# Self-attention in a fused three-block kernel: value projections in free banks, and VectorE's squares, rotation, sums and low weights at other places

**Trace summary.** One profiled execution on the slowest core, in us unless ns is written; L12 is line 12 of the kernel. 1 busy time (PEld: TensorE's weight loads), 2 busy tenths in 40 slices (PEclk: granted clock), 3 DMA queues, 4 the chain that ended last, 5 costly groups with the idle time before them and its releaser, 6 DMA issues.

```text
span 1221.3 us, 32858 instructions
## 1 busy us (share of the span) xinstructions
PE 1192.2 (98%) x12316; PEld 943.4 (77%) x12316; DVE 770.7 (63%) x1839; ACT 624.6 (51%) x1234; POOL 587.4 (48%) x317
## 2 busy tenths in 40 slices
PE   7999999999999999999999999989999988999998
PEld 6877777777777777777777777878888877888786
DVE  4256756666666666765775664567778889637513
ACT  6456656566566556655665656631322247334231
POOL 6922443524425334244253359356666754664561
PEclk9999999999999999999999999999999999999999
DMA  7145555455455555555555542200001112232231
GB/s 286 36 136 136 149 140 159 125 136 152 129 143 138 132 146 135 131 147 135 141 137 138 154 126 81 65 10 19 20 19 24 37 33 83 93 101 84 88 136 70
DMA packets 87885, 132.71 MB, mean 109 GB/s; under 512 B 20369, under 2 KB 24721, under 8 KB 87825
## 3 DMA queue, kind: packets, MB, share of 16 engines
q1 hardware_dynamic: 81632, 123.22, 36.0%
q10 hardware_dynamic: 6192, 8.66, 2.9%
HBM read 61.28 MB, written 4.19 MB: 54 GB/s over the span
## 4 chain that ended last, share of the span: by engine, by line
PE 91%; DVE 4%; issue 2%; ACT 1%; POOL 1%; DMA 1%; SPq 0%; POOLq 0%; DVEq 0%; ACTq 0%
PE psum L218 43%; PE psum L2190 7%; PE psum L1826 7%; PE psum L1132 6%; PE psum L236 5%; PE psum L247 5%; PE psum L292 4%; PE psum L1121 3%; PE psum L874 3%; PE psum L1152 3%; PE psum L1208 1%; PE psum L1165 1%; DMA tok<-in_x 1%; PE psum L278 1%; PE psum L1145 1%
## 5 line engine op out<-in xcount | busy, mean ns | idle before, releaser
L417 DVE CUSTOM_DVE_ANT_0 prob<-psum,mbias 128x512 f32<-128x512 f32 x256 | 165.4, 684 | 202.5 <-PE psum L236 199.1
L335 ACT ACTIVATE prob<-prob,nmx 128x512 f32<-128x512 f32 x256 | 182.7, 714 | 102.1 <-DVE nmx L417 71.2
L341 ACT ACTIVATE prob<-prob,rinv 128x512 f32<-128x512 f32 x256 | 176.3, 712 | 0.0
L440 DVE STREAM_TRANSPOSE blocks<-prob 128x512 f32<-128x512 f32 x240 | 163.2, 699 | 12.5 <-ACT prob L341 12.5
L595 POOL TENSOR_SCALAR ctx_a<-ctx_r 128x1536 fp32r<-128x1536 f32 x16 | 65.5, 4094 | 212.8 <-DMA ctx_r<-in_ctx 180.1
L595 POOL TENSOR_SCALAR ctx_b<-ctx_r 128x1536 fp32r<-128x1536 f32 x16 | 65.5, 4092 | 190.5 <-PE psum L218 150.3
L366 ACT ACTIVATE V<-psum 128x512 f32<-128x512 f32 x120 | 71.7, 598 | 166.0 <-PE psum L218 166.0
L218 PE MATMUL psum<-ctx_b,wk_h 128*128 128x512 f32 x384 | 127.3, 398 | 0.0
L218 PE MATMUL psum<-ctx_a,wk_h 128*128 128x512 f32 x384 | 126.7, 398 | 0.0
L218 PE MATMUL psum<-wv_h,ctx_b 128*128 128x512 f32 x384 | 124.8, 391 | 0.2 <-DVE K L432 0.2
L218 PE MATMUL psum<-wv_h,ctx_a 128*128 128x512 f32 x384 | 124.2, 390 | 0.2 <-DVE K L432 0.2
(11 more groups left out here) (249 smaller groups left out, 2848.0 us busy)
## 6 DMA issues: line engine op xcount, KB each, us to landing
turned<-blocks SPq DMA_DIRECT2D x840, 64.0 KB
ctx_r<-in_ctx SPq DMA_DIRECT2D x32, 768.0 KB
w_r<-in_L_ffn_W SPq DMA_DIRECT2D x64, 256.0 KB, 2.8
turned<-blocks ACTq DMA_DIRECT2D x120, 64.0 KB
xres<-in_x SPq DMA_DIRECT2D x16, 256.0 KB
pX<-squares SPq DMA_DIRECT2D x52, 64.0 KB, 2.0
out<-tok SPq DMA_DIRECT2D x13, 256.0 KB, 3.1
tok<-in_x SPq DMA_DIRECT2D x3, 1024.0 KB, 11.8
```

The lines of the kernel that those rows point to most:

```text
L335: act.activation(prob[:, r, :], prob[:, r, :], ACT.Exp, bias=nmx[:, r:r + 1], scale=-1.0, accum_out=rsum[:, r:r + 1]).then_inc(s_ex, 1)
L341: act.activation(prob[:, r, :], prob[:, r, :], ACT.Copy, scale=rinv[:, r:r + 1]).then_inc(s_pn, 1)
L417: dve.tensor_tensor_reduce(prob[:, r, :], S_bank[r], mbias[:, b, :], 1.0, 3.0e38, ALU.add, ALU.min, nmx[:, r:r + 1]).then_inc(s_mx, 1)
L440: dve.transpose(blocks[q % 2][:, :, r, :, :].rearrange("p g k n -> p k g n"), prob[:, r, :].rearrange("p (k g n) -> p k g n", g=4, n=HD)). ...
```

**Starting point.**

| what | value |
|---|---|
| time, median of 3 | 1224.96 us |
| the profiled execution's own time | 1223.1 us |
| its span | 1221.3 us |
| PE busy | 1192.2 us (98%) |
| DVE busy | 770.7 us (63%) |
| ACT busy | 624.6 us (51%) |
| POOL busy | 587.4 us (48%) |
| chain that ended last, share of PE | 91% |
| self-attention steps, PE | about 799 to 1029 us of the span |

**Computes.**

```python
x = x + _L0_xattn_ref(_layernorm(x), ctx_768, mask_BxS2_bf1, Wq, Wk, Wv, Wo)
x = x + _L0_attn_ref(_layernorm(x), wq, wk, wv, wo)
x = x + _L0_ffn_ref(_layernorm(x), w_router, W1, b1, W2, b2)

def _L0_attn_ref(x, wq, wk, wv, wo):        # x: 32 x 64 x 512, 16 heads
    q, k, v = heads(x @ wq), heads(x @ wk), heads(x @ wv)
    q, k = _rope(q, 10000.0), _rope(k, 10000.0)
    scores = where(causal, einsum('hbqd,hbkd->hbqk', q, k) * scale, -inf)
    o = einsum('hbqk,hbkd->hbqd', softmax(scores), v)
    return merge(o) @ wo
```

**Modification.** The values of tiles 0 and 1 go to bank 1 and those of tile 2 to bank 2 (tile 0 was there before), so that their projections wait for other readers, and the projection of step 2 into bank 2 waits for the copy of tile 2's values. In step 1 VectorE does the squares of tile 0 first, and the low parts of the output weights at the end instead of in step 2. In step 13 (G - 3) the router's dot products come after rotation, mask and maximum, and ScalarE's exponential of tile 13 comes in step 14, behind the copies of values and outputs. In the last step the sum of tile 14 comes ahead of the mask of tile 15.

```diff
+        def values_bank(t):
+            return (1, 1, 2, 3)[t] if isinstance(t, int) and t < 3 else 3
...
 def pe3(pe, t, ph):
...
                 at_least(pe, s3_x, t - 2)
+                if isinstance(t, int) and t == 2:
+                    pe.wait_ge(s3_v, t + 1)
                 project_pair(pe, bank[2], pair, w_h, w_l, (0, 1)).then_inc(s3_Q, 1)
...
-            pe.wait_ge(s3_rk, min(2 * t + 6, 2 * G) if isinstance(t, int) else 2 * t + 6)
-            project_values(pe, bank[3], ph + 1).then_inc(s3_V, 1)
+            if isinstance(t, int) and t == 1:
+                pe.wait_ge(s3_rq, 2 * t + 6)
+            elif not (isinstance(t, int) and t == 0):
+                pe.wait_ge(s3_rk, min(2 * t + 6, 2 * G) if isinstance(t, int) else 2 * t + 6)
+            if isinstance(t, int) and t == 0:
+                pe.wait_ge(s3_v, 1)
+            project_values(pe, bank[values_bank(t + 1)], ph + 1).then_inc(s3_V, 1)
             if has(t - 1):
-                pe.wait_ge(s3_v, t)
+                pe.wait_ge(s3_v, t + 1 if isinstance(t, int) and t == 1 else t)
...
 def act3(act, t, ph):
...
-                copy(v_s[:, par, :], bank[1 if isinstance(t, int) and t == 0 else 3]).then_inc(s3_v, 1)
+                copy(v_s[:, par, :], bank[values_bank(t)]).then_inc(s3_v, 1)
...
             if isinstance(t, int) and t == G - 2:
+                act_exponential(act, t - 1, 1 - par)
                 split_high(act, 0, 0)
...
-            if has(t) and not (isinstance(t, int) and t == G - 2):
+            if has(t) and not (isinstance(t, int) and t >= G - 3):
                 act_exponential(act, t, par)
...
 def dve3(dve, t, ph):
...
+            if scores_sooner and has(t - 1):
+                dve_squares(dve, t - 1, 1 - par)
             if units(t):
                 rotate_low(dve, t)
             if scores_sooner:
                 dve_masked(dve, t, par)
                 dve_max3(dve, t, par)
-            if has(t - 1):
+            elif has(t - 1):
                 dve_squares(dve, t - 1, 1 - par)
-            if isinstance(t, int) and t == 1:
-                shifts(dve, slice(G - 2, G), 2)
-            if isinstance(t, int) and t == 2:
-                dve.wait_ge(s3_wa, 1)
-                dve.tensor_tensor(ow_l[:], ow_r[:], ow_h[:].bitcast(F32), ALU.subtract).then_inc(s3_wd, 1)
-            if isinstance(t, int) and t == G - 3:
-                dve.wait_ge(s4_c, 16 * 7)
-                for n in range(CH - 1):
-                    dve_dot(dve, n)
             if has(t + 4):
                 dve_x(dve, t + 4, ph, bank[0])
             if units(t):
                 rotate_high(dve, t)
             if not scores_sooner:
                 dve_masked(dve, t, par)
                 dve_max3(dve, t, par)
+            if isinstance(t, int) and t == 1:
+                shifts(dve, slice(G - 2, G), 2)
+            if isinstance(t, int) and t == G - 3:
+                dve.wait_ge(s4_c, 16 * 7)
+                for n in range(CH - 1):
+                    dve_dot(dve, n)
...
                 dve_sum(dve, t, par)
+            if isinstance(t, int) and t == 1:
+                dve.wait_ge(s3_wa, 1)
+                dve.tensor_tensor(ow_l[:], ow_r[:], ow_h[:].bitcast(F32), ALU.subtract).then_inc(s3_wd, 1)
...
 def dve_end(dve):
...
+            dve_sum(dve, LAST - 1, 1 - PAR)
             dve_masked(dve, LAST, PAR)
-            dve_sum(dve, LAST - 1, 1 - PAR)
             dve_o(dve, LAST - 2, PAR)
```

**Effect.** New time over old: 0.9936, so faster.

The changed kernel takes 1217.14 us (median of 4 runs, 1216.27 to 1217.64) against 1224.77 us of the kernel before on the same chip: a ratio of 0.9936, 95% interval 0.9919 to 0.9953, so 7.6 us less. The profiled execution took 1217.64 us with a span of 1215.9 us.

A forecast was written before the change was run, and what follows sets the result against it. The prediction took TensorE to bound the whole kernel. First steps 5.2 + 1.2 + 1.0 - 2.0 - 0.5, about 5 us, and last steps 1.8 us gave about 7 us less: 1218.0 us, range 1215.0 to 1221.2.

The forecast's parts named there:

- The main cause: Self-attention: TensorE bounds the kernel and waits only in the first and last steps, so gains there move the end.
- The early waits for bank 3: First steps, value projections of tiles 1 and 2: other banks remove two waits for rotations, about 5.2 us.
- The low output weights: First steps: doing the low weights earlier should remove the 1.0 us wait before the first output projection.
- The wait that comes back: Step 2's projection waits for the copy of tile 2's values, behind tile 1's exponential: TensorE stands about 2 us.
- The clock: First steps, TensorE: 1.2 us of slow matmuls behind the old wait goes, 0.5 us behind the new one returns.
- The end: Last steps: shorter waits for the mask, divided probabilities and tile 15's values, counted as 1.8 us.
- the exponential's new place: Last steps: behind the copy of tile 12's outputs it removes VectorE's 1.82 us wait, TensorE's 1.6 us mask wait.
- The total: Whole kernel: about 7 us less, 1218.0 us; chances 0.92 faster, 0.05 within 0.2%, 0.03 slower.
- The way to the other side: Wait for tile 2's copy grows to all freed, clock stays low, router's dots delay the end: about 1226 us.
- The squares' new place: Step 1, VectorE: squares moved ahead of the mask make tile 1's exponential end some 0.8 us later, near 821.7.

**Why the prediction was right.**

The forecast was 1218.0 us (1215.0 to 1221.2), about 5 us from the first steps of the self-attention and 1.8 us from the last; measured were 1217.14 us.

**The main cause.** TensorE waited for no other engine in the loop's steps, only in the first and last ones, and the change takes waits away there that nothing later absorbs. With the edits of the first steps alone the kernel took 1219.85 us against 1224.50 us, with those of the last steps alone 1221.38 us; 4.65 and 3.12 us add up to 7.8 us, against the 7.6 us of the whole change. In the traces each half shortens only its own stretch: from the scores of tile 0 to those of tile 13 it took 182.1 us before, 178.1 us with the first steps' edits alone and 181.9 us with the last steps' alone; from there to the end 237.2, 237.1 and 234.7 us. The whole change has 177.7 and 234.7 us.

**The early waits for bank 3: right.** The values of tiles 1 and 2 waited 1.43 and 3.81 us for rotations out of that bank. Both waits are gone. With the banks alone changed and VectorE's work at its old places, the first stretch was already 2.8 us shorter (182.1 to 179.35 us).

**The low output weights: right.** The 1.0 us ahead of the first output projection (which began at 835.22 us before, when VectorE had ended the subtraction for these weights at 835.12 us) is gone, and came back when that subtraction was put back into step 2.

**The wait that comes back: right in kind, 2.43 us instead of 2.** The projection of step 2 waits for the copy of tile 2's values, because that copy stands behind the exponential of tile 1 on ScalarE. With that exponential moved behind the copy the wait fell to 0.84 us and the kernel took 1215.37 us.

**The clock: mis-sized.** The prediction took off 1.2 us for slow matmuls behind the old wait, and put back only 0.5 us for the new one. The granted clock shows that the whole cost came back. Below are rows of the view of windows, TensorE alone (stretch, length, busy time and instructions, granted clock, DMA share, GB/s), for the kernel before, the changed one, and the one with the copy ahead of the exponential:

```profile
817.98:821.98 4.00, 0.21 (x1) 1.00 0.24 57
821.98:825.98 4.00, 4.00 (x14) 0.66 0.04 8
825.98:829.98 4.00, 4.00 (x90) 0.92 0.02 4
```

```profile
819.46:823.46 4.00, 1.81 (x69) 1.00 0.00 1
823.46:827.46 4.00, 3.76 (x22) 0.67 0.01 4
827.46:831.46 4.00, 4.00 (x32) 0.90 0.00 0
```

```profile
818.39:822.39 4.00, 3.16 (x81) 1.00 0.00 1
822.39:826.39 4.00, 3.14 (x27) 1.00 0.02 4
```

Behind 3.81 us of standing, and behind 2.43 us as well, a part of the next 8 us runs at 1.2 GHz instead of 2.4 GHz. Before, six matmuls of 512 columns were 0.43 us apart and not 0.23 us, 1.2 us in all; after, fifteen of 256 columns are 0.21 us apart and not 0.12 us, 1.4 us in all. So the clock gave nothing. The Trainium skill, "TensorE: Matmul & The Clock Gate", section "What's actually happening", says that the gate that follows the engine's activity passes half or all of the clock and nothing in between. The spacings agree: within the slow stretch they are uniform, near twice the others (0.43 to 0.23, 0.21 to 0.12), and the 0.66 is an average over both.

Summed up for the first steps: 1.43 + 3.81 + 0.98 us of waits and 1.2 us of clock removed, 2.43 us and 1.4 us brought in, 3.6 us by these rows. The traces show 4.4 us. Counted from scores to scores it is 1.71 us from tile 0 to 1, 1.58 us from 1 to 2, 1.05 us from 2 to 3, and 0.1 us behind that, which is within the spread between executions (0.2 to 0.4 us between kernels that do the same in that stretch). So most of the other 0.8 us stands right at the removed waits: each took 0.1 to 0.2 us more from start to start than its listed length, the matmuls behind it began more slowly, and the product behind the slow values also ran partly slow (0.99 us to the next start, and 0.79 us a step later).

**The end: under-sized, 2.5 instead of 1.8 us.** The prediction named 1.6 us for the mask of tile 14, 0.6 us for the divided probabilities and 0.3 us for a value projection, 2.5 us together, and counted 1.8 us without saying what it took off. The 1.82 us for which VectorE waited behind ScalarE's exponential are gone, and TensorE's 1.55 us ahead of the router's diagonal with them. Of the 2.34 us for the divided probabilities of tile 14, 0.20 us are left, but the gather before them now waits 1.34 us for the mask of tile 15, which stands behind the sum, and the second diagonal 0.34 us: 0.46 us net, where 0.6 us was forecast. The values of tile 14 have lost their 0.30 us, and those of tile 15 now wait 0.22 us for an update of the tokens. These waits add up to 2.1 us; the rest lies in gaps that the view of waits does not list.

That the exponential's new place took VectorE's wait away, as the prediction has it, is not shown, because the edits of the last steps ran only together. The later place of the router's dot products is a rival: with it GpSimd's subtraction of tile 13, for which the exponential waits, ended 6.7 us after that tile's scores and not 9.5 us (987.90 against 993.64 us in the traces). At its old place the exponential would then have held the copies up by about 0.2 us (an estimate from these rows: it could run from about 988.0 to 989.0 us, and the first copy began at 988.75 us).

**The total: near, partly by luck.** The clock and the returning wait took 1.3 us more than forecast; the gaps at the removed waits and the last steps gave about as much more. The way to the other side, a returning wait that grows to all that was freed, came in part only: 2.43 us, with 1.4 us of slow matmuls behind it.

**The squares' new place: worth 0.6 us, though the prediction saw only its cost.** It had them delay mask and exponential by 0.8 us. With squares, shifts and low weights back at their old places TensorE waited 2.15 us for the transfers of the squares instead, and the first stretch was 1.65 us longer than in the changed kernel: 0.64 us of it between the scores of tiles 1 and 2, where the squares act, and 1.05 us between those of tiles 2 and 3, where the low weights act.

**What to carry to other kernels.**

Where the bottleneck engine waits for nothing in the loop, look at the unrolled ends: a PSUM bank that is free there took a write-after-read wait (a matmul waiting until its bank has been read) away whole, and the gain was still there at the end. Follow what the bottleneck engine will then reach first: here a copy behind another instruction on an in-order engine and four transfers decided how much of 6.2 us of waits was kept. Price a wait with the slow matmuls that may follow it, on both sides of the sum, and read from the trace whether they do: the shortened wait of 2.43 us still had 1.4 us of them behind it, as the one of 3.81 us had 1.2 us, while a wait of 2.34 us in the last steps of the kernel before had none.

**What the runs showed of the hardware.**

- The length of a wait alone did not decide whether TensorE's granted clock fell. It fell behind 3.81 us and 2.43 us of standing, and behind 2.15 and 0.84 us with 0.85 us of work between them (the changed kernel with squares, shifts and low weights at their old places). It stayed at 1.00 behind 1.43 us, behind 0.84 and 1.08 us in the first steps with the copy ahead of the exponential, and behind 2.34 us in the last steps of the kernel before. Waits of 0.49 and 1.34 us around the gather's first half stand in the last steps of four kernels: in three traces the clock stayed at 1.00 behind them, in that of the kernel with the copy ahead of the exponential it fell, and the matmuls that took 1.15 and 1.09 us in the changed kernel took 1.93 and 1.88 us. Why it fell there and not behind 2.34 us stays open. Timeline and windows of TensorE, the kernel with the copy ahead of the exponential and then the kernel before:

```profile
999.12 1.93 PE L1817 MATMUL psum<-oh,xn 128*64 128x64 f32 x32 [1.34 <-DVE sm L1465]
1000.97 1.88 PE L1189 MATMUL psum<-ident,sm 128*128 128x128 f32 x8
...
998.33:1002.33 4.00, 3.21 (x39) 0.61 0.95 301
```

```profile
1009.06 1.09 PE L1185 MATMUL psum<-ident,sm 128*128 128x128 f32 x8 [2.34 <-POOL sm L1576]
...
1009.06:1013.06 4.00, 4.00 (x49) 1.00 0.36 132
```

- Four transfers of 64 KB each bring a tile's squares to pX, which the product of probabilities and values reads. One lands 2.0 us after its issue (median), but the four issues follow each other 0.6 us apart on one queue (817.04 to 818.93 us, with the squares at their old place): with the squares done at 816.95 us and TensorE held until 821.20 us, the path costs 4.25 us. The Trainium skill, "DMA: Bandwidth & Descriptors", section "Anatomy of one DMA — SWDGE (gpsimd) path", gives about 2.0 us as the fixed cost of one transfer that GpSimd issues; these are issued by SyncE, and their landing time is the same.
- GpSimd's division of 128x1024 elements takes 1.91 us, but 3.82 us where VectorE's low weights (2.32 us, two operands in SBUF) run at the same time. The Trainium skill, "GPSIMD Engine Reference", section "Specifications", names such instructions of VectorE as those that contend with GpSimd for SBUF; the rows agree. TensorE shows no wait behind it here. The two rows, changed kernel:

```profile
824.53 2.32 DVE L1563 TENSOR_TENSOR ao_l<-ao_r,ao_h 128x2048 fp32r<-128x2048 f32 x1
...
824.79 3.82 POOL L1590 TENSOR_TENSOR sm<-sm,rc 128x1024 f32<-128x1024 f32 x1
```
